# One program for three stages: signals in place of block borders, an earlier index load, and a residual add moved from GpSimd to VectorE

## What was changed

- The indices are loaded by the first DMA, in the block of the constants. GpSimd no longer waits for the other loads before its first gather, and VectorE clears the edge rows in its place.
- `front`, `phase3` and `phase4` become functions that return one routine per engine; all routines run in one block. At the stage borders an engine waits for what it needs: SyncE for all scatters, the gates and the counts before the first expert's load, the other engines for the counts; SyncE for all results sent back and all adds before the first load of the combine stage.
- GpSimd no longer adds `xa` to `s.h`. SyncE stores each group's `xa` (now four buffers) to a DRAM tensor `attended`; in the expert stage it loads the rows of two sequences per expert, and VectorE adds them to `s.h`, one 128x256 add per expert.
- `b1` has its own place, and ScalarE does one gelu of one column before it waits for the expert stage.
- The stores of zeros to `back` follow every second `attended` store, where they followed every second output projection.

The diff without changes of indentation, cut to its core:

```diff
 def constants(nc, ctx, s, ins):
+    s.ids = sb("ids", [P, SEQS], I32)
-    s.counts = sb("counts", [1, E], I32)
+    s.counts = s.number[0:1, :]
...
         @block.sync
         def _(sp):
+            sp.dma_start(s.ids[:], ins["ids"]).then_inc(vec_loaded, 16)
             sp.dma_start(s.vec[:], ins["vecs"]).then_inc(vec_loaded, 16)
-            sp.wait_ge(vec_loaded, 16)
+            sp.wait_ge(vec_loaded, 32)
...
 def embedding(nc, s, ins, ctx, held):
     def gpsimd(pool):
-        for b in range(2):
-            nc.gpsimd.memset(prev[b][:], 0.0).then_inc(edges, 1)
-            nc.gpsimd.memset(next_[b][:], 0.0).then_inc(edges, 1)
-        pool.wait_ge(loaded, 16 * LOADS)
...
     def vector(dve):
+        for b in range(2):
+            V.memset(prev[b][:], 0.0).then_inc(edges, 1)
+            V.memset(next_[b][:], 0.0).then_inc(edges, 1)
...
 def front(nc, s, ins, held):
+    s.b1 = held.enter_context(nc.sbuf_tensor("b1", [P, E * FC], F32))
+    s.warm = held.enter_context(nc.sbuf_tensor("warm", [P, 1], F32))
...
-        xa = several("xa", [P, G, P])
+        xa = several("xa", [P, G, P], count=4)
...
-                with sp.Fori(0, BACK_PARTS) as part:
-                    sp.wait_ge(wo_ps, (part + 1) * (GROUPS // BACK_PARTS))
-                    sp.dma_start(ins["back_parts"][bass.ds(part * P, P)], zeros[:]).then_inc(zeroed, 16)
+            for f in range(GROUPS):
+                sp.wait_ge(xa_done, f + 1)
+                sp.dma_start(ins["attended"][:, f * G:(f + 1) * G, :], xa[f % 4][:]).then_inc(kept_off[f % 4], 16)
+                if f % 2 == 1:
+                    part = f // 2
+                    sp.dma_start(ins["back_parts"][part * P:(part + 1) * P], zeros[:]).then_inc(zeroed, 16)
+            for b in range(4):
+                sp.wait_ge(kept_off[b], 16 * (GROUPS // 4))
...
-                    if on(5):
-                        pool.wait_ge(xa_done, f + 1)
-                        settle(pool, s)
-                        hs = s.h[:, bass.ds(f * G, G), :]
-                        nc_g.tensor_tensor(hs, xa[c5][:], hs, ALU.add).then_inc(sum_done, 1)
...
-                for b in range(4):
-                    pool.wait_ge(scattered[b], 16 * SCATTERS * (GROUPS // 4))
...
-                        after(dve, sum_done, f - 1)
+                    after(dve, kept_off[f % 4], 16 * (f // 4))
...
-def phase3(nc, s, ins):
+def experts_stage(nc, s, ins, held):
...
+        xs = [sb(f"xs{i}", [P, PART, P]) for i in range(2)]
...
         def sync(sp):
             def body(e, quad, ph, on, count):
...
                 by_count(sp, count, load)
+                after(sp, joined, e - 1)
+                sp.dma_start(xs[ph % 2][:], ins["attended"][:, bass.ds(e * PART, PART), :]).then_inc(xs_loaded[ph % 2], 16)
 
+            for done in s.scattered:
+                sp.wait_ge(done, s.all_sent)
+            sp.wait_ge(s.gate_done, 6)
+            sp.wait_ge(s.counted, 1)
             experts(body, sp, 0, 0)
...
         def scalar(act):
+            nc.scalar.activation(s.warm[:], s.vec[:, 0:1], ACT.Gelu_apprx_tanh)
...
+            act.wait_ge(s.counted, 1)
             experts(body, act, 1, 1)
...
         def vector(dve):
...
                 if on(1):
                     by_count(dve, count, later)
+                if on(0):
+                    dve.wait_ge(xs_loaded[ph % 2], 16 * (quad * 2 + ph // 2) + 16)
+                    settle(dve, s)
+                    hs = s.h[:, bass.ds(i * PART, PART), :]
+                    nc.vector.tensor_tensor(hs, xs[ph % 2][:], hs, ALU.add).then_inc(joined, 1)
...
+            dve.wait_ge(s.counted, 1)
             experts(body, dve, 2, 1)
+            dve.wait_ge(joined, E)
...
         def gpsimd(pool):
...
             for b in range(RING):
                 pool.wait_ge(moved[b], issued[b])
+            pool.sem_inc(s.all_back, 1)
...
-def phase4(nc, s, ins, out):
+def combine_stage(nc, s, ins, out, held):
...
+            sp.wait_ge(s.all_back, 1)
+            sp.wait_ge(s.joined, E)
             groups(sp, body)
...
 def build(nc, ins, out):
+    ins["attended"] = nc.dram_tensor("attended", [P, SEQS, P], F32).ap()
...
-        front(nc, s, ins, ctx)
-        phase3(nc, s, ins)
-        phase4(nc, s, ins, out.rearrange("s p n -> p s n"))
+        stages = (front(nc, s, ins, ctx), experts_stage(nc, s, ins, ctx),
+                  combine_stage(nc, s, ins, out.rearrange("s p n -> p s n"), ctx))
+        with nc.Block() as block:
+            @block.sync
+            def _(sp):
+                for stage in stages:
+                    stage.sync(sp)
...
```

More of the change, by code:

```diff
@@ new lines, in tensor, with body, on, scores @@
+        def tensor(pe):
+            embed = emb.tensor(pe)
+            def body(i):
+                ph = i % 4
+                quad = i // 4
+                def on(l):
+                    return 0 <= i - l < GROUPS
+                g, b = i - 2, (ph - 2) % 2
+                w, c = i - 3, (ph - 3) % 2
+                x, d = i - 4, (ph - 4) % 2
+                f, e = i - 5, (ph - 5) % 2
+                r, d6 = i - 6, (ph - 6) % 4
+                o = i - 7
+                def scores(h):
+                    pair = 2 * w + h
+                    pe.wait_ge(q_done, w + 1)
+                    pe.wait_ge(k_done, 2 * w + 2)
+                    after(pe, ex_done, pair - 1)
+                    for half in range(2):
+                        t = 2 * h + half
+                        for r4 in range(4):
+                            lane4 = slice(32 * r4, 32 * r4 + 32)
+                            last = nc.tensor.matmul(p_s[:, pair_cols(r4, half)], q[c][lane4, t * P:(t + 1) * P],
+                                                    kp[c][lane4, :, t * P:(t + 1) * P], start=True, stop=True)
+                    last.then_inc(s_ps, 1)
+                def turned_scores(grp, buf, h, newest):
+                    pair = 2 * grp + h
+                    pe.wait_ge(mx_done, newest)
+                    pe.wait_ge(qa_done, pair + 1)
+                    for half in range(2):
+                        t = 2 * h + half
+                        for eo in range(2):
@@ L728, in turn_out @@
-                    def turn_out(grp, h):
-                        pair = 2 * grp + h
-                        pe.wait_ge(u_done, pair + 1)
-                        pe.wait_ge(qa_done, min(pair + 3, 2 * GROUPS))
-                        after(pe, att_done, pair)
-                        for k4 in range(4):
-                            last = nc.tensor.transpose(p_m[:, k4 * P:(k4 + 1) * P], uu[h][:, k4 * P:(k4 + 1) * P], s.ident[:])
-                        last.then_inc(ta_ps, 1)
-                    if i == 2:
-                        pe.wait_ge(loaded, 16 * LOADS)
@@ new lines, in turned_scores, with turn_max @@
+                                last = nc.tensor.matmul(p_s[:, at:at + P], kp[buf][lane4, eo, t * P:(t + 1) * P],
+                                                        qa[h][lane4, 2 * half + eo, :], start=True, stop=True)
+                    last.then_inc(st_ps, 1)
+                def turn_max(h):
+                    pair = 2 * w + h
+                    pe.wait_ge(mx_done, pair + 1)
+                    after(pe, att_done, pair - 2)
+                    for k4 in range(4):
+                        at = k4 * P + 16 * (k4 % 2)
+                        last = nc.tensor.transpose(p_m[:, k4 * P:(k4 + 1) * P], mxp[:, at:at + P], s.ident[:])
+                    last.then_inc(mt_ps, 1)
@@ new lines, in weigh @@
+                def weigh(h):
+                    pair = 2 * x + h
+                    pe.wait_ge(ex_done, pair + 1)
+                    pe.wait_ge(v_done, x + 1)
+                    after(pe, u_done, pair)
+                    for half in range(2):
+                        for eo in range(2):
+                            k4 = 2 * half + eo
+                            for r4 in range(4):
+                                last = nc.tensor.matmul(p_v[32 * r4:32 * r4 + 32, k4 * P:(k4 + 1) * P],
+                                                        vone[d][:, 2 * h + half, 2 * r4 + eo, :], et[h][:, r4, k4, :],
+                                                        start=True, stop=True)
+                    last.then_inc(pv_ps, 1)
@@ new lines, in turn_out @@
+                def turn_out(grp, h):
+                    pair = 2 * grp + h
+                    pe.wait_ge(u_done, pair + 1)
+                    pe.wait_ge(qa_done, min(pair + 3, 2 * GROUPS))
+                    after(pe, att_done, pair)
+                    for k4 in range(4):
+                        last = nc.tensor.transpose(p_m[:, k4 * P:(k4 + 1) * P], uu[h][:, k4 * P:(k4 + 1) * P], s.ident[:])
+                    last.then_inc(ta_ps, 1)
+                if i == 2:
+                    pe.wait_ge(loaded, 16 * LOADS)
@@ new lines, in body @@
+                if i == 3:
+                    pe.wait_ge(emb.r_done, GROUPS)
+                    pe.wait_ge(emb.vb_done, 2 * GROUPS)
+                if i == 5:
```

(215 more changed lines are left out.)

1231 lines of the change are left out of this document (494 added, 737 removed).

## What the kernel has to compute

```python
def reference(x, ...):                       # x: 128 x 128 token ids
    h = _L0_tok_ref(x, conv_w)               # gather 3 rows per token and add them
    h = h + _L0_attn_ref(_layernorm(h), ...) # squared-relu attention with a gate
    h = h + _L0_ffn_ref(_layernorm(h), ...)
    return h

def _L0_ffn_ref(x, ...):                     # B=128, S=128, H=128, E=64, F=512
    x1 = layernorm(x, ln1_g, ln1_b)
    ...                                      # 8-head softmax attention
    x = x + attn_out
    x2 = layernorm(x, ln2_g, ln2_b).reshape(B * S, H)
    probs = jax.nn.softmax(x2 @ wr, axis=-1)
    gate_v, gate_i = jax.lax.top_k(probs, 2)
    ...                                      # position of each token in its expert, capacity C
    buf = jnp.zeros((E, C, H)).at[ef, posc].add(tok)
    h = jax.nn.gelu(jnp.einsum('ech,ehf->ecf', buf, w1) + b1[:, None, :])
    y = jnp.einsum('ecf,efh->ech', h, w2) + b2[:, None, :]
    ys = y[ef, posc] * (gf * keep)[:, None]
    return x + ys.reshape(T, 2, H).sum(axis=1).reshape(B, S, H)
```

## The kernel as it stood

| | us |
|---|---|
| time, median of 3 (lowest to highest) | 1386.73 (1386.14 to 1388.97) |
| the profiled execution's own time | 1381.74 |
| its span in the profile | 1380.0 |
| TensorE busy | 1136.7 (82%) |
| VectorE busy | 896.9 (65%) |
| GpSimd busy | 859.5 (62%) |
| ScalarE busy | 816.0 (59%) |

### Profiler output for the unedited kernel

The page is one execution under the profiler, slowest core; times in us unless marked ns, Lnnn a source line. Parts: engine busy times, 40 slices in busy tenths (PEclk is TensorE's granted clock), DMA queues, the critical chain, the costliest instruction groups (busy, mean ns, idle before and its releaser), DMA issues. The chain is left out here.

```text
span 1380.0 us, 35920 instructions
## 1 busy us (share of the span) xinstructions
PE 1136.7 (82%) x11313; PEld 921.5 (67%) x11314; DVE 896.9 (65%) x2708; ACT 816.0 (59%) x1674; POOL 859.5 (62%) x1077
## 2 busy tenths in 40 slices
PE   0999999998799999999999998517998899889400
PEld 0678888886567777777777776415777777777400
DVE  1789888985579998999999888611222232223187
ACT  1777777775578777777877776203344443344265
POOL 6888888753327888887888887753353443444333
PEclk9999999999999999999999999658999999999855
DMA  6888888860101111111111111113534554445299
GB/s 206 263 261 259 266 265 271 253 212 1 70 33 58 66 56 54 55 46 46 45 59 54 41 40 41 39 35 105 173 102 160 184 168 140 160 127 191 79 361 323
DMA packets 112343, 185.25 MB, mean 134 GB/s; under 512 B 17181, under 2 KB 80192, under 8 KB 110128
## 3 DMA queue, kind: packets, MB, share of 16 engines
q1 hardware_dynamic: 87952, 134.48, 28.7%
q0 software_dynamic: 24224, 48.72, 11.8%
HBM read 91.73 MB, written 87.62 MB: 130 GB/s over the span
## 5 line engine op out<-in xcount | busy, mean ns | idle before, releaser
L647 POOL DMA_INDIRECT slots<-b_rows,b_sidx x256 | 255.0, 996 | 75.9 <-issue 74.7
L1384 POOL DMA_INDIRECT back<-c_yl,c_dl x97 | 94.3, 973 | 155.3 <-DVE c_yl L1344 131.4
L984 DVE TENSOR_REDUCE b_mxp<-b_s 128x16 f32<-128x2048 f32 x64 | 146.7, 2292 | 55.7 <-PE b_s L686 55.6
L220 POOL DMA_INDIRECT a_emb<-in_table,a_ids x128 | 144.6, 1129 | 41.5 <-issue 35.3
L1310 ACT ACTIVATE c_ht<-c_ph,c_b 128x128 f32<-128x128 f32 x256 | 73.0, 368 | 160.7 <-PE c_ph L1266 160.7
L858 ACT ACTIVATE b_et<-b_s 128x2048 f32<-128x2048 f32 x64 | 120.2, 1878 | 32.7 <-PE b_s L701 30.5
L1302 ACT ACTIVATE c_htl<-c_ph,c_b 128x384 f32<-128x384 f32 (+3 forms) x132 | 73.6, 574 | 55.2 <-PE c_ph L1240 53.1
L1240 PE MATMUL c_ph<-c_xtl,w 128*128 128x384 f32 (+3 forms) x264 | 91.5, 498 | 14.2 <-DVE c_xtl L1335 13.5
L1384 POOL DMA_INDIRECT back<-c_y,c_d x64 | 62.1, 971 | 59.0 <-DVE c_y L1360 47.6
L701 PE MATMUL b_s<-b_qa,b_kp 32*128 32x128 f32 x2048 | 75.1, 283 | 15.2 <-DVE b_mxp L984 15.0
L1266 PE MATMUL c_ph<-c_xt,w 128*128 128x128 f32 x512 | 73.0, 287 | 14.3 <-issue 9.0
(11 more groups left out here) (169 smaller groups left out, 3142.8 us busy)
## 6 DMA issues: line engine op xcount, KB each, us to landing
w<-in_w SPq DMA_DIRECT2D x64, 576.0 KB
slots<-a_zrow SPq DMA_DIRECT2D x64, 528.0 KB, 5.2
back<-b_zeros SPq DMA_DIRECT2D x16, 1024.0 KB, 4.2
d_got<-back SPq DMA_DIRECT2D x32, 512.0 KB, 5.8
out<-d_res POOLq DMA_DIRECT2D x32, 256.0 KB, 5.4
a_prev<-a_emb SPq DMA_DIRECT2D x32, 224.0 KB
a_next<-a_emb SPq DMA_DIRECT2D x32, 224.0 KB
c_x<-slots SPq DMA_DIRECT2D x64, 66.0 KB
```

Source lines behind the costliest of these rows:

```text
L220: nc.gpsimd.indirect_dma_start(emb[e % AHEAD][:, t, :], None, ins["table"], bass.IndirectOffsetOnAxis(ap=ids[:, e * G + t:e * G + t + 1], ...
L647: nc_g.indirect_dma_start(ins["slots"], bass.IndirectOffsetOnAxis(ap=sidx[:, 2 * (z * G + t) + kk:2 * (z * G + t) + kk + 1], axis=0), rows ...
L984: V.tensor_reduce(mxp[:, 16:16 + 4 * P].rearrange("p (k r z) -> p r k z", k=4, z=32)[:, :, :, 0], p_s[:].rearrange("p (r k j) -> p r k j", ...
L1384: nc.gpsimd.indirect_dma_start(ins["back"], bass.IndirectOffsetOnAxis(ap=index, axis=0), rows, None, bounds_check=2 * TOKENS - 1, oob_is_e ...
```

## Expected

TensorE was taken to bound the attention stage and the chain of experts the expert stage, both untouched; savings of 5.5 + 4 + 5 + 1.3 = 15.8 us took 1386.7 us to 1371 us, range 1362 to 1380 us.

## Measured

Change in run time: -1.1%.

The changed kernel takes 1369.6 us (median of 4, 1367.2 to 1373.7) against 1386.4 us: ratio 0.9891, 95% interval 0.985 to 0.9931 (the two medians alone give 0.988). The forecast was 1371 us.

What follows compares the result with a forecast made beforehand.

Steps and rivals of the forecast that it cites:

- the two block borders: Stage borders before the expert and combine stages: the blocks' own ends, 2.5 us each, come off, -5 us.
- the split of the 7.56 us: Last scatter to the expert stage's first issues: part is landing, which stays; 2.5 us is the block's own end.
- The early indices: Start: with indices loaded in the constants block, GpSimd's first gather moves from 9.63 to near 4 us, -5.5 us.
- The add off GpSimd's tail: Attention tail: the last three residual adds, 1.26 us and a small gap each, come off GpSimd's scatters, about -4 us.
- The gelu's table load: In front of the first gelu: the table load of 1.28 us goes behind the scatters, -1.3 us.
- The adds on VectorE: Expert stage: 64 adds near 0.39 us each fit in VectorE's 89.9 us idle, 1.4 us per expert.
- The rival: Expert stage: late `attended` parts stall VectorE at all 64 experts, some 50 us, about 1420 us; chance of slower 0.06.

## Looking back

### Why the prediction was right, and which terms were not

**The main cause is the two block borders.** The forecast took 2.5 us off each, 5 us in all. They gave 11.3 us: from the end of the last scatter to the first expert load 7.56 us became 1.94 us, and from the last send to the first load of the combine stage 6.90 us became 1.25 us. With one block per stage put back and the rest of the change kept, the kernel took 1383.3 us, the same as the kernel before beside it (ratio 1.0001, 0.9984 to 1.0017): without the borders' time the change gains nothing. The two borders were 10.0 us longer there than in the changed kernel, of 16.3 us between the two profiles; the rest lies in stages whose code was the same.

The first step that failed is the split of the 7.56 us. The forecast held that most of it was the landing of the scatters, which stays. After the change SyncE waits for that landing and issues the load 1.94 us after the last scatter, so at most that much was landing; the rest was the block's end. With the blocks put back the last packet of the scatters ended 0.83 us after its issue, and then no DMA packet at all ran for 6.4 us, so the time is neither the landing nor a load of code. It is long only behind the two stages, which both end with GpSimd's indirect DMAs: three empty blocks more, two of them between the stages, changed the ratio from 1.0001 (0.9984 to 1.0017) to 1.0005 (0.9985 to 1.0025), and 0.5 to 0.8 us were to be seen at each border. What the engines do in those 5 us the profile doesn't show, and that the indirect DMAs are the reason is argued, not shown.

**The early indices: right, a little smaller.** Forecast 5.5 us. The first gather moved from 9.63 to 4.58 us and the first statistics of the softmax attention from 319.52 to 314.99 us, 4.5 us. The forecast had the gather near 4 us, as if the constants' block would end when it did before. It now ends when the indices have landed too: SyncE's first load behind it is issued at 3.64 us instead of 2.95.

**The add off GpSimd's tail: about half.** Forecast 4 us, from the last three adds in GpSimd's unbroken run of scatters. The forecast counted an add's whole time, 1.26 us and a small gap. But where the add stood, GpSimd now sits idle for 0.76 us before the first scatter of a group, instead of 0.17 us behind the add. Before:

```profile
885.39 1.26 POOL L637 TENSOR_TENSOR h_all<-b_xa,h_all 128x512 f32<-128x512 f32 x1
886.82 1.08 POOL L647 DMA_INDIRECT slots<-b_rows,b_sidx  x1 [0.17 <-issue]
```

and after:

```profile
877.89 0.20 POOL L632 TENSOR_TENSOR b_rs<-b_nm,b_rs 128x4 f32<-128x4 f32 x1 [0.18 <-POOL b_rs L626]
878.85 1.08 POOL L646 DMA_INDIRECT slots<-b_rows,b_sidx  x1 [0.76 <-issue]
```

That leaves some 0.7 us per group, 2 us for three. From GpSimd's first instruction for the third last group to the last scatter, the two kernels with the add on GpSimd took 61.8 us each, and the four without it 59.5, 59.6, 59.6 and 61.0 us. Over the whole stretch from the first statistics to the last scatter the gain does not stand out: 596.9 us twice with the add on GpSimd, and 593.7, 596.3, 596.3 and 597.4 us without. The four kernels without it have the same code there and differ by 3.7 us. Part of that arises at the start of the stretch, where the first to the fifth statistics are 43.2 us apart in the changed kernel and 45.7 to 45.8 us in the other three. Part arises between the last two statistics, 10.0 us apart in the changed kernel, 9.1 us in two of the others and 11.4 us in the third. There TensorE's work thins out (in the changed kernel 8.0 us busy from 850 to 860 us, 3.2 us from 870 to 880 us), and its granted clock falls from the higher to the lower of its two levels, 2.4 and 1.2 GHz: from 860 to 870 us it averaged 0.83 of full speed in the changed kernel, 1.00 in the two with 9.1 us and 0.75 in the one with 11.4 us.

**The gelu's table load: right, a little smaller.** Forecast 1.3 us. The load of 1.28 us now stands at 886 us, behind the last exponential and before the end of the scatters, and the way from the first expert load to the first gelu went from 6.42 to 5.44 us. The Trainium skill gives about 1.283 us for such a load (ScalarE: Activation LUTs, What ACT_TABLE_LOAD costs); the trace agrees with 1.28 us. Of the further 1.38 us that the Trainium skill gives there for a drain nothing shows here: before the change the first gelu began as the load ended, at 931.35 us.

**The adds on VectorE: the second step that failed.** Forecast no cost, since VectorE idled 89.9 us in front of the experts' operand, 1.4 us per expert, and an add takes 0.43 us. The expert stage became 7.0 us longer, from 365.6 to 372.6 us. With the add back on GpSimd, all else kept, it took 362.7 us and the kernel 1360.8 us (ratio 0.9849, 0.9826 to 0.9872), so this part of the change costs some 7 to 10 us of the whole. The ratios alone do not prove it, since the change as a whole has 0.985 to 0.9931. The stage does: it took 362.7 and 365.6 us in the two profiles with the add on GpSimd, and 372.6, 374.4 and 375.7 us in the three with the add and its loads. With VectorE's adds but without their loads it took 369.6 us. By these single profiles about 7 us belong to the adds and 3 to the loads.

The mean of 1.4 us misled, for two reasons. Of the 89.9 us, 26.4 us were one wait at the border, before the first expert, and only 61.3 us lay behind the first gelu, 1.0 us per expert. And the experts are not alike. Where an expert has many rows VectorE has long pauses. Where several experts in a row have few, one follows another in about 1.9 us with hardly a pause of TensorE. After a few of them the 16 DMA engines are nearly full as well (busy 0.93 of the time, at 298 GB/s, from 1082 to 1090 us before). There whatever delays an engine or a load shows. VectorE waited for `attended` rows 12 times, 19.0 us in all, and TensorE's waits in front of an expert's first product grew from 9.0 to 20.6 us. In one such row, one expert followed another after 3.6 to 3.7 us in the three profiles with the loads of `attended`, and after 2.3 to 2.7 us in the three without. The Trainium skill's rule that the DMAs issued from the queues of SyncE, ScalarE and GpSimd all run on the same 16 DMA engines and interleave (Trainium Kernel Development and Optimization, Key Constraints) fits the waits for the loads; no run here separates it from the longer row of issues on SyncE.

Part of TensorE's waits lies in one place: from the third to the eighth expert's first product, which holds the first pass through the experts' loop, it took 21.5 us before and 21.1 us with the add on GpSimd, but 25.5 us in the change and 25.2 us without the loads. So 4 us come with the add there, whether it has loads or not. What TensorE waited for in them the profile doesn't name. It does show that code is loaded in that stretch: from 930 to 960 us one of the two queues that load instructions brought eight blocks of 16 KB, in the change as with the add on GpSimd, and from 960 to 1280 us at most one. That TensorE waited for its code there is likely but not shown, and why it waits longer with the adds stays open.

**The rival.** The forecast's way to the other side was that the rows land late and put VectorE into the chain of the experts, for some 50 us. It named part of the mechanism, the waits for late rows, and had the size wrong: it was priced as if all 64 experts were hit, and VectorE waited for its rows 12 times.

So the total came out near the forecast by luck: two errors, 6.3 us too little at the borders and 7.0 us too little cost in the expert stage, nearly cancelled. The smaller misses, 1.0 us at the start, 0.9 us in the attention stretch and a combine stage that was 1.6 us shorter without a reason that was found, weigh little beside them.

### What to carry to other kernels

A block border right behind a stage that ends with GpSimd's indirect DMAs cost 4 to 6 us more here than a wait on the transfers' semaphores in one program, and an empty block only 0.5 to 0.8 us: where stages follow each other, let the engine that needs the data wait on the semaphores. Before 5 us at a border are put down to a landing, look for packets in that time; here there were none. Before work is moved into an engine's idle time, look at how that idle time is spread: a mean of 1.4 us per expert had room for an add of 0.43 us, but nearly a third of it was one wait before the first expert, and the stretches of short experts had no room. And a change with several parts is best timed part by part: with the moved add left out this one gained 22 us (ratio 0.9849, 0.9826 to 0.9872), where the whole of it gained 15 to 17 us (0.9891, 0.985 to 0.9931).

### What the runs showed of the hardware

- At the end of a block whose stage ends with GpSimd's indirect DMAs, 5.5 us passed from the end of the last issue to the next block's first instruction, although nothing in GpSimd's program waited for them and no DMA packet ran for 6.4 us (912.99 to 919.37 us, with one block per stage put back). An additional empty block took 0.5 to 0.8 us.
- A scatter of 128 rows of 528 bytes had landed, by its semaphore, at most 1.9 us after its issue ended; with blocks put back its last packet ended 0.83 us after.
- In the first pass through the loop over the experts, one queue of instruction loads brought eight blocks of 16 KB in 30 us; in the 320 us after that it brought at most one.
- The same code from the first statistics of the softmax attention to the last scatter took 593.7 to 597.4 us in four profiles, so a difference of 3 us in one pair of profiles says nothing about a cause in that stage.
